# A cap of three adjacency loads in flight, and one product cut into two stretches, in a two-pass graph layer

## The edit

Loads of blocks 1 to 4 get one more wait: load s of a block is issued only once the load three before it (in this block, or of the block before) has landed. The second chunk of block 2's product, slots 8 to 15, is cut into slots 8 to 11 and 12 to 15, with the products for loads 7, 8 and 9 of block 3 between them instead of behind. VectorE transposes y of block 3 before its first slot of block 3 instead of before its fifth, and ScalarE copies y of block 3 before it takes out the sums of block 2's second chunk instead of after.

```diff
@@ -304,6 +304,9 @@
                     elif b > 3:
 
                         sp.wait_ge(t_ready, FIRST[b - 2] + (SA[b - 2] if SUP * (s + 1) <= PA else 2 * SA[b - 2]))
+                    if 1 <= b < 5:
+
+                        landed(sp, *((b, s - 3) if s >= 3 else (b - 1, s + NS - 3)))
                     if b >= 5:
 
                         if s in (1, 2, 3):
@@ -430,11 +433,7 @@
             copy_y(2, 0)
             move_sums(1, 1)
             copy_y(2, 1)
-
-            move_sums(2, 0)
-            move_sums(2, 1)
-            copy_y(3)
-            for b in range(3, NB):
+            for b in range(2, NB):
                 move_sums(b, 0)
                 if b < LAST:
                     copy_y(b + 1)
@@ -615,7 +614,7 @@
                 y_after[FIRST[b - 1] + SA[b - 1] + R] = b
 
             y_after[FREE + 8] = LAST
-            y_after[FIRST[3] + R] = 3
+            y_after[FIRST[3]] = 3
             for b in range(NB):
                 for k in range(2 * SA[b] if b < PREV else SA[b] if b == PREV else 0):
                     if number(b, k) in y_after:
@@ -855,8 +854,9 @@
             behind(3, 2, 3)
             product(2, 4, 8)
             behind(3, 4, 5, 6)
-            product(2, 8, 16)
+            product(2, 8, 12)
             behind(3, 7, 8, 9)
+            product(2, 12, 16)
             behind(4, 0, 1, 2, 3, 4)
             for b in range(3, LAST):
                 product(b, 0, 8)
```

## The program it belongs to

```python
u = par_u[0] * par_u[1] * (diag_u[:, None] * ego_u @ W_u) + ego_u
i = par_i[0] * par_i[1] * (diag_i[:, None] * ego_i @ W_i) + ego_i
e = jnp.concatenate([u, i], axis=0)
h = adj @ (adj.T @ e)
out = layernorm(h) * ln_gamma + ln_beta + x
return layernorm_without_affine(x + out)
```

## The kernel as it stood

| | before |
|---|---|
| time, median of 3 runs | 398.61 us (398.02 to 398.92) |
| the profiled execution's own time | 397.75 us |
| its span | 395.9 us |
| TensorE busy | 379.6 us (96%) |
| VectorE busy | 269.4 us (68%) |
| ScalarE busy | 103.3 us (26%) |
| GpSimd busy | 86.6 us (22%) |
| read from HBM | 106.35 MB |
| GB/s from 50 to 100 us | 385 to 386 |

### Profiler output for the unedited kernel

How to read it: one execution, slowest core, us unless ns; L and a number is a source line. 1 busy time by engine, 2 the same in 40 slices (tenths; PEclk the granted TensorE clock), 3 DMA queues, 4 the chain that set the end, 5 groups by cost and what they waited for, 6 DMA issues and landing times.

```text
span 395.9 us, 15179 instructions
## 1 busy us (share of the span) xinstructions
PE 379.6 (96%) x7046; PEld 253.4 (64%) x7046; DVE 269.4 (68%) x277; ACT 103.3 (26%) x255; POOL 86.6 (22%) x100
## 2 busy tenths in 40 slices
PE   7989999999999999999999999999999999999990
PEld 6867766656566666666666666666666666666770
DVE  6888452765808494857749394956758493999874
ACT  3121310401160260152026013401610260152232
POOL 2300030303391320304030320403040231302022
PEclk9999999999999999999999999999999999999997
DMA  7999999999992988989797888989897988300011
GB/s 238 351 348 356 385 386 384 386 387 386 385 378 72 346 275 306 307 274 341 269 327 275 298 281 310 313 258 312 285 330 259 342 282 290 108 3 3 3 68 66
DMA packets 61300, 108.63 MB, mean 274 GB/s; under 512 B 2219, under 2 KB 15148, under 8 KB 61238
## 3 DMA queue, kind: packets, MB, share of 16 engines
q1 hardware_dynamic: 60928, 107.52, 78.3%
q10 hardware_dynamic: 310, 0.15, 0.1%
HBM read 106.35 MB, written 1.31 MB: 272 GB/s over the span
## 4 chain that ended last, share of the span: by engine, by line
PE 85%; DVE 5%; SPq 3%; DMA 2%; issue 2%; ACT 1%; POOLq 0%; POOL 0%; DVEq 0%
PE psum L782 42%; PE psum L737 40%; DVE ring L569 3%; SPq L317 2%; DMA ring<-in_adj_dram 2%; PE psum L799 1%; DVE turned L569 1%; ACT y_rep L408 1%; PE psum L807 1%; SPq L287 1%; POOLq L55 0%; POOL x_all L374 0%; DVE x_all L642 0%; DVE turned L636 0%; DVE h_sums L677 0%
## 5 line engine op out<-in xcount | busy, mean ns | idle before, releaser
L569 DVE STREAM_TRANSPOSE turned<-ring 128x1280 f32<-128x1280 f32 x140 | 198.3, 1478 | 67.5 <-PE psum L782 66.9
L737 PE MATMUL psum<-ring,e_all 128*64 128x256 f32 (+1 forms) x1760 | 179.4, 361 | 3.2 <-DMA ring<-in_adj_dram 1.2
L782 PE MATMUL psum<-turned,y_rep 32*64 32x320 f32 x4480 | 159.3, 430 | 1.4 <-issue 1.2
L737 PEld LDWEIGHTS psum<-ring,e_all 128*64 128x64 f32 x1760 | 119.4, 137 | 64.0 <-issue 13.1
L782 PEld LDWEIGHTS psum<-turned,y_rep 32*64 32x64 f32 x4480 | 99.9, 132 | 56.5 <-issue 10.3
L357 POOL TENSOR_TENSOR h_sums<-h_new,h_sums 128x320 f32<-128x320 f32 x72 | 60.3, 871 | 273.0 <-ACT h_new L421 273.0
L408 ACT COPY y_rep<-y_own 32x256 f32<-32x256 f32 (+1 forms) x152 | 59.5, 391 | 82.4 <-DVE y_own L579 80.6
L421 ACT COPY h_new<-psum 128x320 f32<-128x320 f32 x72 | 28.9, 428 | 165.9 <-PE psum L782 146.9
L579 DVE STREAM_TRANSPOSE y_own<-psum 128x256 f32<-128x256 f32 (+1 forms) x11 | 4.6, 423 | 43.8 <-PE psum L737 43.8
L569 DVE STREAM_TRANSPOSE ring<-ring 128x1280 f32<-128x1280 f32 x20 | 28.1, 1475 | 0.1
L782 PE MATMUL psum<-ring,y_rep 32*64 32x320 f32 x640 | 22.8, 430 | 0.1
(11 more groups left out here) (56 smaller groups left out, 79.4 us busy)
## 6 DMA issues: line engine op xcount, KB each, us to landing
ring<-in_adj_dram SPq DMA_DIRECT2D x90, 1024.0 KB, 6.5
ring<-in_adj_dram SPq DMA_DIRECT2D x20, 512.0 KB, 9.0
x_all<-in_x_dram SPq DMA_DIRECT2D x5, 256.0 KB, 4.7
out_dram<-x_all SPq DMA_DIRECT2D x2, 384.0 KB, 2.5
out_dram<-x_all SPq DMA_DIRECT2D x2, 256.0 KB, 2.1
ring<-in_constants_dram ACTq DMA_DIRECT2D x1, 96.0 KB, 3.3
ring<-in_weights_dram ACTq DMA_DIRECT2D x1, 32.0 KB, 3.0
ring<-in_weights_dram SPq DMA_DIRECT2D x1, 32.0 KB, 4.1
```

The costliest lines, as they stand in the source:

```text
L569: nc.vector.transpose(slot(n).rearrange("p (m t i) -> p t m i", i=Q, m=GA), of.rearrange("p t (m j) -> p t m j", j=Q)).then_inc(t_ready, 1)
L737: mm = pe.matmul(y_ps(b)[D * c:D * (c + 1), 0:cols], e_all[:, t * D:(t + 1) * D], panels(b)[:, t, cols * c:cols * (c + 1)], start=(t == 0) ...
L782: mm = pe.matmul(h_ps(b, chunk)[g][D * h:D * (h + 1), 0:PW], y_rep[b % 2][rows, m * D:(m + 1) * D], by_half[rows, i, h], start=(m == 0 and ...
```

## A guess before measuring

TensorE was taken to bound the kernel where the change acts; 398.61 us less 0.86 and 0.45 x 0.88 gave about 397.35 us. It predicted 397.4 us, 8 times in 10 between 396.5 and 398.6 us.

## On the chip

The kernel now needs 0.83% more time.

The changed kernel took 401.74 us (median of 5 runs, 400.36 to 404.19) against 398.56 us before (median of 5, 398.02 to 398.92): ratio 1.0083, 95% interval 1.0061 to 1.0106. It is slower by about 3.2 us. The profiled execution is the slowest of the five: 404.19 us, with a span of 402.4 us.

What follows compares the result with a forecast made beforehand.

Steps and rivals of the forecast that it cites:

- The step that failed: Load stream under the cap: three loads in flight keep the rate; two left hold 2 MB, about 5 us, so TensorE should not starve.
- Its sum: Whole kernel: 398.61 - 0.86 - 0.45 x 0.88, about 397.35 us; 396.87 us with both pauses gone, 397.75 us with one gone.
- the pause of 0.86 us in block 2's second chunk: TensorE, after 173 of that chunk's 256 matmuls: cutting it into 4 and 4 slots was expected to remove 0.86 us.
- instructions that came late: Explanation of TensorE's pauses of 0.88 and 0.86 us: instructions reached it late while data loads held the transfer engines at 386 GB/s.
- The first pause: TensorE's 0.88 us pause, put down to issue: its removal by three loads in flight was near even, counted as 0.45 x 0.88.
- strongest rival: GpSimd's doubling of x beside six VectorE transposes with about 1 us of slack slows them, stalling TensorE: about 399.6 us.

## Looking back

### Why the prediction was wrong

**The main cause.** The prediction had the kernel at 397.4 us, faster by 1.2 us. It became slower by 3.2 us (401.74 against 398.56 us) because the cap of three loads was laid on block 1 too, whose loads are 512 KB and not 1 MB. Three such loads are 1.5 MB in flight. With a landing time of 5.6 us they allow about 281 GB/s, and the trace carries 283 GB/s from 24 to 44 us, where it had carried 360. TensorE had no lead there yet (it already waited 1.2 us for loads between 20 and 60 us before the change) and now waited 5.1 us. Four other kernels bear it out: the cap without the split took 401.33 us against 398.26 us, as slow as the whole change; the split without the cap took 397.03 us; with the cap kept on the 1 MB loads alone it was 398.22 us; and with six 512 KB loads in flight in block 1, 397.82 us. TensorE's waits for loads between 20 and 60 us part the traces the same way: 4.2 and 5.1 us where block 1 is under the cap of three, 1.0 to 2.2 us in the other four.

**The step that failed.** The prediction said that three loads in flight leave the stream as thick as it was, and that two loads left behind one that lands still hold 2 MB, about 5 us of stream, so that TensorE should not starve. Its sum held nothing for waits on loads. For the loads of 1 MB the rate did hold (385 GB/s from 80 to 100 us). In block 1 two loads hold 1 MB, which at 350 GB/s is 3.0 us of stream. The 512 KB were in the profile, in the list of loads. Three of them at 350 GB/s would take 4.5 us; they took 5.6, so about 1.1 us between a load's issue and its landing was not covered by the bytes of the three. The sum should have held 3.1 us for block 1's cap, the difference in ratio between the change and the kernel with block 1 uncapped (1.0083 - 1.0004, times 398.6 us). The Trainium skill, page DMA: Bandwidth & Descriptors, section "Anatomy of one DMA — SWDGE (gpsimd) path", says for transfers issued by GpSimd that about 2 us of each is fixed and is mostly the completion; SyncE issued these, and the 1.1 us measured here is the part that the other loads in flight did not hide; no run here times a load by itself, so none tests the 2 us.

**The split.** The prediction expected the pause of 0.86 us in block 2's second chunk to go when the chunk was cut, and took it for instructions that came late. It went in all four traces with the split and stayed, 0.82 us after the same 173 matmuls, in the trace with the cap alone. The term was too small: alone the split was worth 1.2 us, and the chunk with the pause had taken 10.40 us where 8.80 us are usual. That instructions came late is borne out too: the pause ended 1.3 us after a packet of TensorE's instructions had landed (last section). What the prediction did not reckon with is that behind the cap this gain cannot be seen: the cap alone and the cap with the split have the same ratio (1.0082 and 1.0083, of four and five runs). In all three kernels that have the split and a cap on the 1 MB loads the lateness turns up at the next long product, the first of block 3: it took 10.25 us in the trace of the whole change, with a pause of 0.71 us, 9.55 us with block 1 uncapped and 9.26 us with six loads in flight there, against 8.80 us before, with the cap alone and with the split alone. The pause of 1.01 us further on stands in the trace of the whole change only. Why that packet comes later when both are there was not traced.

**The first pause.** TensorE's other pause, 0.88 us at 41.31 us among block 1's matmuls, was called near even to go with the cap. It is absent in all four traces with a cap and there in both without one. But the cap on the 1 MB loads, which removes it, cost about 1.2 us net (398.22 against 397.03 us with the split in both). What is seen of that cost is a wait of 0.73 us for a load of block 2 and the 0.75 us by which the product of block 3 is longer; it was not taken apart further.

**The other way to a slower time.** The prediction's strongest rival was that the doubling of x on GpSimd would run beside VectorE's transposes and slow them. The doubling did move there, from 108.85 us before to 119.84 us. Timeline of the kernel after:

```profile
108.90 0.45 DVE L578 STREAM_TRANSPOSE y_own<-psum 128x256 f32<-128x256 f32 x1 [2.81 <-PE psum L736]
109.38 6.63 ACT L411 COPY y_rep<-y_own 32x256 f32<-32x256 f32 x16 [12.93 <-DVE y_own L578]
...
119.84 5.03 POOL L341 TENSOR_TENSOR x_all<-x_all 128x512 f32<-128x512 f32 x5
...
123.50 9.87 DVE L568 STREAM_TRANSPOSE turned<-ring 128x1280 f32<-128x1280 f32 x7 [7.49 <-PE psum L781]
```

Seven transposes in 9.87 us are 1.41 us each, and before, six that ran from 120.33 us, after the doubling, took 8.48 us, also 1.41 us each: nothing slowed. TensorE's pause beside them is put down to issue, not to VectorE. So the direction missed for a reason that the prediction had looked at and put aside, not for the one that it named.

### What to carry to other kernels

A cap on transfers in flight has to be set in bytes, not in loads: bytes in flight divided by the landing time is the rate that it allows, and both stand in the list of loads with their sizes. Check it for the smallest loads that it covers, and for the place where the consumer has the least lead, which is usually the start. Time the two halves of a change by themselves and together: here the split alone gained 1.2 us, the cap alone lost 3.1 us, and both together lost as much as the cap alone.

### What the runs showed of the hardware

- TensorE's pauses put down to issue come at fixed places in its program, a multiple of about 128 matmuls apart. In the trace of before the first comes after 34 matmuls of a stretch, the second after 173 and a third (0.36 us, at 212.41 us) after 151; between them lie 1,019 and 2,042 matmuls, which is 7.96 and 15.95 times 128. In the trace of after the three pauses are 638 and 1,021 matmuls apart, 4.98 and 7.98 times 128. Each matmul has its weight load, so 128 of them are 256 instructions. The queue marked "instruction" with the larger volume moved 0.90 MB in 55 packets, about 16.4 KB each, and 14,092 matmuls and weight loads over 55 are 256.
- The pauses are late packets of that queue. By the packets' times in the six traces, each of the 11 pauses of 0.25 us or more that begin after 20 us ended 1.19 to 1.44 us after such a packet had landed, and at the same place in the program it is the same packet: the fourth of the 55 at the first pause of before, the twelfth at the second, the 28th at the third. At the first product of block 3 the fifteenth packet landed 1.3 to 1.6 us before it was needed in the three traces where that product is long, and 2.2 to 3.0 us before in the three where it takes 8.80 us (the place of need is reckoned at 128 matmuls a packet). Why some packets come so late is open.
- The Trainium skill, page Runtime: NRT & Kernel Launch, section "Instruction fetch mechanics", says that instructions are fetched in blocks of 16 KiB, 256 of them, which the trace agrees with, and that the cost of crossing a boundary is mostly hidden; here most crossings show nothing, and a few show pauses of up to 1.01 us, with 1.60 us lost around the one of 0.86 us (10.40 against 8.80 us).
- After 2.90 us without work TensorE's granted clock fell to 0.59 over the next 3.2 us; 16 matmuls took 3.19 us in place of 1.95, and the product behind them 4.94 us in place of 4.57. After a wait of 1.80 us at the same place, in the kernel with the cap alone, it stayed at 1.00. So the wait of 2.90 us cost 1.6 us more by the clock.
